# Scaling attention probabilities on GpSimd before they are turned, instead of scaling the output

## The edit

`rsum` and `rinv` now hold one step each. After every step's exponentials VectorE inverts the two row sums, GpSimd multiplies the two 128x512 tiles of exponentials by the broadcast reciprocals in place, and TensorE waits for that before it turns them. The broadcast, its two transposes and its copy are gone, and the output is only copied from PSUM. In odd steps TensorE makes the value products before the turning, and VectorE copies the output and inverts before it copies the turned tile; in even steps it inverts after that copy.

```diff
@@ buffers and semaphores
-        rsum = sb("rsum", [128, 2, G, 2])
-        rinv = sb("rinv", [128, 2, G, 2])
-        rx = sb("rx", [128, 2, G, 2, HD])
+        rsum = sb("rsum", [128, 2, 2])
+        rinv = sb("rinv", [128, 2, 2])
-        Rsb = sb("Rsb", [128, 2, G, 128])
@@ GpSimd, step
-                if 1 <= s <= own and s % G == 0:
-
-                    k = n // G - 1
-                    pool.wait_ge(rinv_ready, k + 1)
-                    if k >= 2:
-                        pool.wait_ge(r_turned, k - 1)
-                    pool.sem_inc(pool_passed, 1)
-                    pool.tensor_copy(rx[:, k % 2, :, :, :].rearrange("p a h d -> p (a h) d"),
-                                     rinv[:, k % 2, :, :].rearrange("p a h -> p (a h)").unsqueeze(2)
-                                     .to_broadcast([128, 2 * G, HD])).then_inc(rx_ready, 1)
+                if s < own:
+
+                    pool.wait_ge(rinv_ready, n + 1)
+                    for h in range(2):
+                        pool.tensor_tensor(Ms[:, n % 2, h, :], Ms[:, n % 2, h, :],
+                                           rinv[:, n % 2, h:h + 1].to_broadcast([128, S]),
+                                           ALU.mult).then_inc(weighed[h], 1)
@@ VectorE, step
-                if 1 <= s <= own and s % G == 0:
-
-                    k = n // G - 1
-                    for h in range(2):
-                        dve.wait_ge(expd[h], n)
-                    if k >= 2:
-                        dve.wait_ge(rx_ready, k - 1)
-                    dve.sem_inc(dve_passed, 1)
-                    dve.reciprocal(rinv[:, k % 2, :, :], rsum[:, k % 2, :, :]).then_inc(rinv_ready, 1)
...
+                if s % 2:
+                    if 2 <= s < own:
+                        copy_output(n)
+                    invert(s, n, own)
                 if 1 <= s <= own:
                     m = n - 1
                     dve.wait_ge(turned[1], m + 1)
...
                     dve.tensor_copy(PT[:, m % (G + 1), 1, :, :].rearrange("p a q -> p (a q)"), TR[1][:, :]).then_inc(pt_ready[1], 1)
+                if s % 2 == 0:
+                    invert(s, n, own)
...
-                if 2 <= s <= own + 1 and (s - 1) % G == 0:
-                    k = (n - 1) // G - 1
-                    dve.wait_ge(pv_done, k + 1)
-                    dve.wait_ge(r_copied, k + 1)
-                    if k >= 2:
-                        dve.wait_ge(projected, G * (k - 1))
-                    dve.sem_inc(dve_passed, 1)
-                    dve.tensor_tensor(OT[:, k % 2, :, :].rearrange("p a q -> p (a q)"), PV[:, 0:G * 128],
-                                      Rsb[:, k % 2, :, :].rearrange("p a q -> p (a q)"), ALU.mult).then_inc(ot_ready, 1)
+                if s == own + 1:
+                    copy_output(n)
...
+            def invert(s, n, own):
+
+                if s < own:
+                    for h in range(2):
+                        dve.wait_ge(expd[h], n + 1)
+                    if n >= 2:
+                        dve.wait_ge(weighed[1], n - 1)
+                    dve.sem_inc(dve_passed, 1)
+                    dve.reciprocal(rinv[:, n % 2, :], rsum[:, n % 2, :]).then_inc(rinv_ready, 1)
+
+            def copy_output(n):
+                k = (n - 1) // G - 1
+                dve.wait_ge(pv_done, k + 1)
+                if k >= 2:
+                    dve.wait_ge(projected, G * (k - 1))
+                dve.tensor_copy(OT[:, k % 2, :, :].rearrange("p a q -> p (a q)"), PV[:, 0:G * 128]).then_inc(ot_ready, 1)
@@ ScalarE
-                if n >= 2 * G:
-                    act.wait_ge(rinv_ready, n // G - 1)
+                if n >= 2:
+                    act.wait_ge(rinv_ready, n - 1)
...
-                               accum_out=rsum[:, n // G % 2, n % G, h:h + 1]).then_inc(expd[h], 1)
+                               accum_out=rsum[:, n % 2, h:h + 1]).then_inc(expd[h], 1)
...
-                if 2 <= s <= own + 1 and (s - 1) % G == 0:
-
-                    k = (n - 1) // G - 1
-                    act.wait_ge(pv_done, k + 1)
-                    if k >= 2:
-                        act.wait_ge(ot_ready, k - 1)
-                    act.activation(Rsb[:, k % 2, :, :].rearrange("p a q -> p (a q)"), PV[:, 256:256 + G * 128],
-                                   ACT.Copy).then_inc(r_copied, 1)
@@ TensorE, step (the value products stand ahead of the turning now)
+                if 2 <= s <= own + 1 and (s - 1) % G == 0:
+
+                    k = (n - 1) // G - 1
+                    if k >= 1:
+                        pe.wait_ge(ot_ready, k)
...
+                    mm.then_inc(pv_done, 1)
                 if 1 <= s <= own:
 
                     m = n - 1
                     for h in range(2):
-                        pe.wait_ge(expd[h], m + 1)
+                        pe.wait_ge(weighed[h], m + 1)
...
                         mm.then_inc(turned[h], 1)
-                if 2 <= s <= own + 1 and (s - 1) % G == 0:
-
-                    k = (n - 1) // G - 1
-                    if k >= 1:
-                        pe.wait_ge(ot_ready, k)
-
-                    pe.wait_ge(rx_ready, k + 1)
-                    for a in range(G):
-                        mm = pe.transpose(PV[:, 256 + 128 * a:256 + 128 * a + 128],
-                                          rx[:, k % 2, a, :, :].rearrange("p h d -> p (h d)"), ident[:, :])
-                    mm.then_inc(r_turned, 1)
...
-                    mm.then_inc(pv_done, 1)
```

More of the change, by code:

```diff
@@ L364, in build @@
         pv_done = sem("pv_done")
-        rinv_ready, rx_ready, r_turned, r_copied = sem("rinv_ready"), sem("rx_ready"), sem("r_turned"), sem("r_copied")
+        rinv_ready = sem("rinv_ready")
+        weighed = [sem(f"weighed{h}") for h in range(2)]
         ot_ready = sem("ot_ready")
@@ L1227, in step @@
                     fill(name, 4 * NP * g + own)
-                if 1 <= s <= own:
-                    m = n - 1
-                    for h in range(2):
-                        pe.wait_ge(expd[h], m + 1)
[L1233 to L1240, removed]
                 if 2 <= s <= own + 1 and (s - 1) % G == 0:
@@ L1265, in step @@
                     mm.then_inc(pv_done, 1)
+                if 1 <= s <= own:
+                    m = n - 1
+                    for h in range(2):
+                        pe.wait_ge(weighed[h], m + 1)
+                        if m >= 1:
+                            pe.wait_ge(pt_ready[h], m)
+                        if s == 1:
+                            pe.wait_ge(fill_read[4 + h], TURNS[g][4 + h])
+                        for c in range(QT):
+                            mm = pe.transpose(TR[h][:, c * 128:c * 128 + 128], Ms[:, m % 2, h, c * 128:c * 128 + 128],
+                                              ident[:, :])
+                        mm.then_inc(turned[h], 1)
                 if G + 2 <= s <= own and s % G == 0:
```

## The program it belongs to

```python
def _mha(s, t, kv_w, q_w, o_w, o_b, mask):
    ...
    scores = jnp.einsum('bhqd,bhkd->bhqk', q, k) * D ** (-0.5)
    scores = jnp.where(mask[:, None] == 0, jnp.float32(-1000000000.0), scores)
    attn = jax.nn.softmax(scores, axis=-1)
    o = jnp.einsum('bhqk,bhkd->bhqd', attn, v)
    o = o.transpose(0, 2, 1, 3).reshape(t.shape[0], t.shape[1], H * D)
    return o @ o_w + o_b

def step(t, p):
    ...
    t = _mha(tn, tn, skv, sq, sow, sob, tgt_mask) + t
    tn = _ln(t, norm_g, norm_b)
    t = _mha(src, tn, ckv, cq, cow, cob, src_mask) + t
    tn = _ln(t, pg, pb)
    t = t + (jax.nn.relu(tn @ w1 + b1) @ w2 + b2)
```

## Baseline

| what | value |
|---|---|
| time, median of 2 runs | 1918.09 us (1916.39 to 1919.79) |
| the profiled execution, its own time | 1916.66 us |
| its span | 1914.9 us |
| busy PE / weight loads | 1750.2 us (91%) / 1454.3 us (76%) |
| busy DVE / ACT / POOL | 1244.1 (65%) / 1182.8 (62%) / 317.0 us (17%) |
| L1238, turning: weight loads, mean | 2880, 141 ns |
| L1017 exponentials / L839 masked extremes, mean | 715 / 686 ns |
| L892 output times reciprocals / L1040 copy of these, mean | 425 / 383 ns |

### One profiled run, no edit

How to read it: one execution, slowest core, us unless ns; L and a number is a source line. 1 busy time by engine, 2 the same in 40 slices (tenths; PEclk the granted TensorE clock), 3 DMA queues, 4 the chain that set the end, 5 groups by cost and what they waited for, 6 DMA issues and landing times. The chain is left out here.

```text
span 1914.9 us, 44913 instructions; the slowest of 8 cores (1907.0 to 1914.9 us)
## 1 busy us (share of the span) xinstructions
PE 1750.2 (91%) x14957; PEld 1454.3 (76%) x14957; DVE 1244.1 (65%) x3427; ACT 1182.8 (62%) x2958; POOL 317.0 (17%) x677
## 2 busy tenths in 40 slices
PE   5999899899999989989985999899899899999986
PEld 3787688688778868868873787688688688778865
DVE  3676667667667666766753676667667667666763
ACT  1766666576576666657642766666576576666653
POOL 1012112201201211220121012112102201211210
PEclk9999999999999999999986999999999999999997
DMA  6451371253246136226302551371352245137130
GB/s 168 115 147 34 78 170 50 65 145 90 60 96 160 24 81 165 58 61 144 100 8 53 125 137 34 82 187 35 78 149 67 67 113 136 35 82 184 38 82 2
DMA packets 196657, 177.41 MB, mean 93 GB/s; under 512 B 43216, under 2 KB 187472, under 8 KB 194128
## 3 DMA queue, kind: packets, MB, share of 16 engines
q1 hardware_dynamic: 196432, 174.52, 36.7%
HBM read 54.85 MB, written 0.07 MB: 29 GB/s over the span
## 5 line engine op out<-in xcount | busy, mean ns | idle before, releaser
L1017 ACT ACTIVATE Ms<-Ms,nmax 128x512 f32<-128x512 f32 x720 | 514.4, 715 | 351.0 <-DVE nmax L839 348.9
L839 DVE CUSTOM_DVE_ANT_0 Ms<-SC,cap 128x512 f32<-128x512 f32 x720 | 467.6, 686 | 101.4 <-PE SC L1225 95.9
L1238 PE MATMUL TR<-ident,Ms 128*128 128x128 f32 x2880 | 374.0, 273 | 0.0
L1238 PEld LDWEIGHTS TR<-ident,Ms 128*128 128x128 f32 x2880 | 327.8, 141 | 45.3 <-issue 36.6
L1261 PE MATMUL PV<-PT,V 128*64 128x128 f32 x5760 | 354.2, 276 | 0.0
L1224 PE MATMUL SC<-KS,Z 128*128 128x512 f32 x720 | 323.9, 450 | 13.5 <-DVE KS L777 11.2
L1261 PEld LDWEIGHTS PV<-PT,V 128*64 128x64 f32 x5760 | 310.7, 137 | 30.2 <-issue 30.2
L871 DVE COPY PT<-TR 128x512 f32<-128x512 f32 x360 | 247.9, 689 | 73.2 <-PE TR L1238 72.0
L1225 PE MATMUL SC<-KS,Z 128*128 128x512 f32 x720 | 285.9, 397 | 0.0
L594 POOL COPY rx<-rinv 128x256 f32<-128x256 f32 x180 | 71.6, 398 | 881.9 <-DVE rinv L850 880.6
L1030 ACT ACTIVATE PT<-TR 128x512 f32<-128x512 f32 x360 | 208.4, 579 | 3.3 <-PE TR L1238 2.1
(11 more groups left out here) (152 smaller groups left out, 2273.6 us busy)
## 6 DMA issues: line engine op xcount, KB each, us to landing
Z<-Zs SPq DMA_DIRECT2D x720, 128.0 KB, 2.4
KS<-Ks SPq DMA_DIRECT2D x192, 128.0 KB, 2.6
cqo_sb<-cqo SPq DMA_DIRECT2D x12, 1024.0 KB, 8.4
wk_sb<-wk SPq DMA_DIRECT2D x12, 512.0 KB, 5.5
wv_sb<-wv SPq DMA_DIRECT2D x12, 512.0 KB, 8.1
ckv_sb<-ckv SPq DMA_DIRECT2D x12, 512.0 KB, 6.4
wq_sb<-wq SPq DMA_DIRECT2D x12, 512.0 KB, 4.2
wo_sb<-wo SPq DMA_DIRECT2D x12, 512.0 KB, 4.3
```

What stands on the lines that cost most here:

```text
L839: dve.tensor_tensor_reduce(Ms[:, n % 2, h, :], SC[h][:, :], cap[:, s // NP, :], -SCALE, 3.0e38, ALU.add, ALU.min, nmax[:, n % 2, h:h + 1]) ...
L1017: act.activation(Ms[:, n % 2, h, :], Ms[:, n % 2, h, :], ACT.Exp, scale=-1.0, bias=nmax[:, n % 2, h:h + 1], accum_out=rsum[:, n // G % 2, ...
L1238: mm = pe.transpose(TR[h][:, c * 128:c * 128 + 128], Ms[:, m % 2, h, c * 128:c * 128 + 128], ident[:, :])
```

## Measured

The edit cost 1.2% of the run time.

| | before | after |
|---|---|---|
| time, median | 1917.73 us (6 runs) | 1941.35 us (7 runs) |
| ratio after / before | | 1.0122, 95% interval 1.0109 to 1.0135 |
| profiled execution: time, span | 1916.66, 1914.9 us | 1940.78, 1939.0 us |
| mean granted TensorE clock, by core | 0.972 to 0.978 | 0.974 to 0.979 |

What follows compares the result with a forecast made beforehand. TensorE, busy 91% of the span, was taken to bound the kernel. 1918 - 74 + 36 + 34 = 1914 us, put at 1916 us for a delayed factor for the normalisations; range 1868 to 1978 us.

Steps and rivals of the forecast that it cites:

- The saving of 74 us: TensorE, each pair of steps: two transposes of broadcast reciprocals go, 0.41 us in each of 180 pairs, 74 us.
- The stall for scaled tiles: Steady steps: TensorE waits for tiles crossing GpSimd, a mean new stall of 0.2 us per pair, 36 us in all.
- the edges: Each layer's start and end, where nothing hides the added latency: about 34 us over 12 layers.
- The estimated chain: Odd steps: output copy, reciprocal, GpSimd multiplies; some 3.0 us from the value products' end to the second scaled tile.
- The start of a layer: Layer start: TensorE already waits there, so nothing hides the added latency; 2 us at each start.
- The end of a layer: Layer end: added latency of 1.3 us each, less 0.5 us because the ScalarE copy before the output is gone.
- The strongest way to the other side: Odd-step chain of copy, reciprocal and two multiplies stalls TensorE 0.7 us in every pair, 90 us more; about 2005 us.

## Review

### Why the prediction missed

The forecast was 1916 us, no real change; the kernel took 1941.35 us, 1.2% slower. The time lay inside the range of 1868 to 1978 us, the direction was missed.

**The main cause, and the step that failed.** The kernel is slower because TensorE waits in two new places, for keys that are written late and for scaled tiles, 24 to 28 us each, and these waits outweigh the work that it was spared.

The forecast summed a saving on TensorE, a stall for scaled tiles and a price at each layer's start and end, and put everything else that could make TensorE wait at nothing. That is the step that failed. A step is one query tile and one pair of heads, 32 to a layer. The change makes TensorE turn tiles behind the value products in odd steps. ScalarE and VectorE work their lists in order, and in steps 3 and 5 of every layer their copies of the turned tiles stand ahead of key products that they must still write to SBUF (late key fills). In a step 3 of the traces the turning starts 2.11 us later in the step than before and the two copies 0.95 and 1.42 us later, the keys with them, and TensorE waits 1.64 us before the scores of step 4, where it waited 0.36 us before. On average steps 3 and 5 grew by 1.21 and 0.81 us. With nothing changed but that the two engines take these key fills first, the kernel took 1917.72 us, 24 us less, which is the size of the whole net slowdown. With the order changed alone, on the kernel before, the same steps grew by 1.46 and 1.05 us with no GpSimd scaling in it.

It is not the only wait of that size. With the scaling of all but one column left out and the order kept, the kernel took 1917.61 us, also 24 us less; with both edits 1889 us, 52 us less. These are two separate waits, and either one is as large as the net slowdown. The forecast had a term for the second and none for the first.

**The saving of 74 us (0.41 us in each of 180 pairs): mis-sized.** It measured 0.27 us in the odd steps where nothing else happens, 48 us over 180. Start us, us, engine, line, operation, tiles, count, [idle before] of TensorE's weight loads around step 17 of one layer, before:

```profile
756.65 0.19 PEld L1224 LDWEIGHTS SC<-KS,Z 128*128 128x128 f32 x1 [0.17 <-issue]
...
760.69 0.91 PEld L1238 LDWEIGHTS TR<-ident,Ms 128*128 128x128 f32 x8
...
761.57 0.25 PEld L1249 LDWEIGHTS PV<-ident,rx 128*128 128x128 f32 x2
...
761.98 1.07 PEld L1261 LDWEIGHTS PV<-PT,V 128*64 128x64 f32 x20 [0.17 <-issue]
```

And after:

```profile
762.79 0.19 PEld L1219 LDWEIGHTS SC<-KS,Z 128*128 128x128 f32 x1
...
766.71 0.64 PEld L1142 LDWEIGHTS X<-tnT,wq_sb 128*128 128x128 f32 x4
...
767.47 1.73 PEld L1237 LDWEIGHTS PV<-PT,V 128*64 128x64 f32 x32
...
769.37 0.74 PEld L1252 LDWEIGHTS TR<-ident,Ms 128*128 128x128 f32 x7 [0.17 <-issue]
```

The 0.41 us was two weight loads (0.25 us) and a gap (0.17 us) behind them. The loads went, the gap did not. Before, the loads paused twice for 0.17 us, ahead of the value products and, behind these, ahead of the next scores (the row at 756.65). After, they pause 0.12 us ahead of the value products (767.35 to 767.47) and 0.17 us ahead of the turning, and the scores follow the turning without one. The forecast said "provided that nothing else makes TensorE wait", and still entered the whole.

**The stall for scaled tiles (36 us) and the edges (34 us): right mechanism, too large.** Leaving out the scaling of all but one column of each tile, with every wait kept, took away 24 us in all, stalls and edges together (28 us when the key fills were taken first), where I had 70. The estimated chain was good: in odd steps GpSimd starts behind the output copy and the reciprocal, and in a step 16 of the trace its second tile was done 0.39 us after TensorE had loaded the last of the first (765.02 against 764.63). It is late in few steps of a layer: on the slowest core TensorE's weight loads waited 83 times for it, 37.0 us in total, close to the 36 us put in. But part of what a shorter wait gives is lost again later (step 19 took 5.11 us without the scaling and 4.80 with it), so waits do not turn into time one for one.

**The start of a layer (2 us each): wrong.** Steps 0 to 2 take 11.07 us before and 11.01 us after, with one odd step's saving of 0.27 us in it. The forecast took TensorE's low busy share there as a place where nothing hides the added latency. The timeline of the changed kernel shows what TensorE waits for (start of a layer, same columns as above):

```profile
698.88 2.04 POOL L590 TENSOR_TENSOR Ms<-Ms,rinv 128x512 f32<-128x512 f32 x2 [6.45 <-DVE rinv L898]
...
699.39 0.42 DVE L776 TENSOR_TENSOR KS<-X,KS 64x256 fp32r<-64x256 f32 x1
...
699.87 0.97 PEld L1129 LDWEIGHTS X<-tnT,wk_sb 128*128 128x128 f32 x8 [1.10 <-DVE KS L776]
...
700.76 0.91 PEld L1252 LDWEIGHTS TR<-ident,Ms 128*128 128x128 f32 x8
```

TensorE waits for a key fill to be read, loads the next one, and turns at 700.76 with no wait: the scaling of the two tiles, done at 700.92, fits under it. A low busy share says that an engine waits, not for what.

**The end of a layer (1.3 us less 0.5 us): about right.** Step 31 and the tail grew by 0.39 us; with the saving of 0.27 us, which the sum counts apart, added back that is 0.66 us, where 0.8 us was forecast. Leaving the scaling out made them 0.44 us shorter.

**The sum, as measured.** 1918 - 48 for the transposes = 1870. The kernel with both waits relieved took 1889 us, so some 19 us go elsewhere. The means over steps show most of the place: beside a saving of 0.27 us each, steps 3, 9, 13 and 19 of that kernel are 0.40, 0.62, 0.18 and 0.38 us too long, together 17 us over eleven layers. The cause is shown in part: on the slowest core its weight loads wait 27.2 us for query fills, where those of the kernel before wait 19.5 us. The rest is open. Then come 24 to 28 us for the keys and as much for the GpSimd detour, the two together 52 us. That is 1941.

That the time still fell inside the range is in part luck: the saving was 26 us too large and the key fills and the other steps, 43 to 47 us, were missing, while the price of the scaling was 42 to 46 us too high, and these errors nearly cancel. The strongest way to the other side, 0.7 us of stall for GpSimd in every pair and 2005 us, did not happen in the change. Something like it, at 1987.89 us, happened when the scaling was kept and the old order put back: there TensorE's weight loads waited 140.5 us for scaled tiles.

### What to carry to other kernels

When work is moved within one engine's list, list what every other engine does behind its wait for that work, and find the step where one of those results is needed first. A steady step tells the saving; the exceptions of a layer can take it back (here two steps in 32 took 24 of 48 us). A wait that vanishes with a removed instruction is kept in the sum only if nothing with a wait of its own takes its place.

### What the runs showed of the hardware

GpSimd went from 317 to 975 us busy, half the span, beside VectorE at 66% and ScalarE at 58%. The main groups of these did not slow down measurably: the masked extremes took 686 ns before and 687 after, the exponentials 715 and 718, VectorE's copies of turned tiles 689 and 690, and GpSimd's own multiply 1040 ns against 1049 of the same shape before. A multiply of a single column still took 190 ns.
